# Two-layer graph network on eight cores: an order of its own for the first four graphs of the main phase

## The chip, the cores and the metric

The kernel runs on one Trainium2 chip. All 8 cores run the same program, each on 16 of the 128 graphs, without exchange between them. The metric is the device time of one execution in microseconds, that of the slowest core; smaller is better.

## What is computed

`x` holds 128 graphs of 120 nodes with 512 features; all share one adjacency matrix `adj`. Each of two layers is applied to a layer norm followed by ReLU, and its result is added to `x`.

```python
# layer 0 (N = 120 nodes, D = 512, HID = 128); U: eigenvectors of the normalized Laplacian of A
h   = relu(einsum('vn,bvd->bnd', U, features) @ W1 + b1)
x   = h @ W2 + b2
g_x   = maxpool2(conv(x, g_w, g_b)).transpose(0, 2, 1)
theta = conv(x, th_w, th_b).transpose(0, 2, 1)
phi   = maxpool2(conv(x, ph_w, ph_b))
f   = einsum('blc,bcm->blm', theta, phi)
y   = einsum('blm,bmc->blc', softmax(f), g_x).transpose(0, 2, 1)
z   = batchnorm(conv(y, wo_w, wo_b)) + x
out = einsum('nv,bvd->bnd', U, z) + z
# layer 1, per graph: zl = h @ W_lang.T, zg = h @ W_grav.T, v = h @ W_V.T
K   = w * rownorm(relu(cos(zl, zl)) * adj) + (1 - w) * rownorm(exp(-dist2(zg) / 2s^2) * adj)
out = (K @ v) @ W_O.T
```

## The kernel before

In its first part, up to about 570 us, each core solves the eigenproblem of the shared adjacency matrix. Beside that it prepares the weights and makes the front product `y_all` of its 16 graphs, so that the main phase begins with the eigenvectors `u`.

The main phase treats the graphs in four groups ("quads") of four. `body(t, ...)` is written out for each engine: 16 slots per group, and `stages(slot, ...)` says which step of which graph stands in a slot. Each engine has one strict program order, and semaphores join the engines. While group t goes through layer 0 of the reference (`layer1` in the code), group t - 1 goes through layer 1 of the reference (`layer2`). So in the first group, `body(0, 0, True, False, False)`, there is only `layer1` work.

The steps of `layer1` for graph i, with the lines of the profile:

- 0: TensorE multiplies `y_all` by `u` (L1398), ScalarE makes `hid` (L1545).
- 1: TensorE multiplies `hid` by `w2` into bank bB (L1404), VectorE adds the bias and writes `xo` (L1633).
- 2: TensorE makes the `ph` product into bC (L1409) and the `g` product into bD (L1412); VectorE takes the pairwise maxima `phi` (L1636) and `gp` (L1639).
- 3: TensorE makes `psi` (L1415) and `gt` (L1420, into bB); ScalarE copies both out (L1548, L1550).
- 4: TensorE makes the scores into bD and bE (L1427), VectorE the row maxima `nmax` (L1644), ScalarE the exponentials with their sums (L1555), VectorE the reciprocal (L1648) and the scaling of `prob` (L1651).
- 5: TensorE transposes `prob` (L1437), VectorE copies one half of it (L1655), ScalarE the other (L1560).
- 6: TensorE multiplies `prob_t` and `gt` into bB, called wy here (L1447), VectorE makes `zt` (L1658).
- 7: TensorE multiplies `zt` by `ut_i` into bC (L1454); VectorE adds `x` (L1663), makes the statistics (L1665 to L1670), waits for GpSimd's power (L1376) and makes the shift (L1672).

In the first group TensorE's order is: step 0 of graph i, step 4 of graph i - 1, 16 products on idle data (L58, from `warm_products`), step 1 of graph i, step 5 and step 6 of graph i - 1, step 2 of graph i, step 7 of graph i - 1, step 3 of graph i. Steps 4 to 7 of the fourth graph stand in the first slots of the second group, with the first transposes of the second layer (L1472) and its products (L1459). ScalarE's `relu` of graphs 0 and 1 of the group (L1594) stands in slots 9 and 13.

Of the kernel before, what the change touches and what calls it, by code (L numbers as in the profile page):

```python
# [7 lines left out]
ACT = mybir.ActivationFunctionType  # L8
AX = mybir.AxisListType
# [6 lines left out]
B, N, D = 128 // CORES, 120, 512  # L16
HID = 128
P = 128
# [27 lines left out]
WARM_COLUMNS = 256  # L46
WARM_TAIL, WARM_END, WARM_SOFTMAX, WARM_LAST = 12, 4, 16, 12

# [797 lines left out]

AHEAD_FIRST, AHEAD_FIRST_ALONE = (1,), (0, 1)

# [55 lines left out]
RELU_SLOT = [9, 13]  # L904
LATE_STEPS = ["grav", "mix"]
assert VECTOR_SLOT["inv_l"] <= PART_SLOT["RL", 0] and VECTOR_SLOT["lang"] <= VECTOR_SLOT["diag_g"]

# [65 lines left out]
def build(nc, x, adj, w, out):  # L973
    with ExitStack() as ctx:
# [313 lines left out]
        phi, gp = sb("phi", [HID, MP]), sb("gp", [HID, MP])  # L1288
        psi, gt = sb("psi", [N + 1, MP]), sb("gt", [P, MC, N])
        nmax, psum_, rsum = (sb(n, [P, LC]) for n in ("nmax", "psum_row", "rsum"))  # L1290
# [26 lines left out]
        with ExitStack() as own:  # L1317
# [5 lines left out]

            def quads(body):

                def run(eng):
                    body(0, 0, True, False, False)
                    body(1, 1, True, True, False)
                    for t in range(2, QUADS):
                        body(t, t % 2, True, True, True)  # L1330
                    body(QUADS, 0, False, True, True)
                    body(QUADS + 1, 1, False, False, True)
                return run

            def stages(slot, first, second):

                i, c = slot // HALF, slot % HALF
                behind, ahead = [(i - 1, HALF + c)] * (first if i else second), [(i, c)] * first
                return ahead + behind if c in (AHEAD_FIRST if second else AHEAD_FIRST_ALONE) else behind + ahead

            @block.sync
            def _(sp):
# [18 lines left out]

                quads(body)(sp)

# [3 lines left out]
            @block.gpsimd  # L1367
            def _(pool):
                def body(t, par, first, second, third):
                    for slot in range(SLOTS):  # L1370
                        for i, s in stages(slot, first, second):
                            if s == 7:

                                n = t * QUAD + (i + 1)
                                pool.wait_ge(L["eps"], n)
                                nc.gpsimd.tensor_tensor(rs2[par if i >= 0 else 1 - par][:, i % QUAD:i % QUAD + 1], ve2[:, :],  # L1376
                                                        keep.half_power[0:N, 0:1], ALU.pow).then_inc(L["rstd"], 1)
                        if second and "diag_l" in vector_steps(slot):
# [5 lines left out]

                quads(body)(pool)

            @block.tensor
            def _(pe):
                def layer1(t, par, i, s, first):
# [15 lines left out]
                    elif s == 2:  # L1405
# [3 lines left out]
                        nc.tensor.matmul(bC[:, :], ph_t[:, :], xo[:, :], start=True, stop=True).then_inc(L["ph"], 1)  # L1409
                        if not (begun and i == 0):  # L1410
                            pe.wait_ge(L["ptc0"], m)
                        nc.tensor.matmul(bD[:, :], g_t[:, :], xo[:, :], start=True, stop=True).then_inc(L["g"], 1)  # L1412
                    elif s == 3:
                        pe.wait_ge(L["phi"], n)
                        nc.tensor.matmul(bA[0:N + 1, 0:MP], th[:, :], phi[:, :], start=True, stop=True).then_inc(L["psi_ps"], 1)  # L1415
                        pe.wait_ge(L["gp"], n)
                        if not (begun and i == 0):
                            pe.wait_ge(L["z"], m)
# [4 lines left out]
                    elif s == 4:  # L1423
                        pe.wait_ge(L["psi"], n)
                        for c in range(LC):
# [3 lines left out]
                            if c % 2:  # L1429
                                last.then_inc(L["f0" if c < 2 else "f1"], 1)  # L1430
                        if begun:
                            warm_products(nc, keep.idle, rot[2], WARM_SOFTMAX)
                    elif s == 5:
# [6 lines left out]
                    elif s == 6:  # L1440
                        for mc in range(MC):
                            pe.wait_ge(L[f"ptc{mc}"], n)
                            if mc == 0:
                                pe.wait_ge(L["gt"], n)
                                if first:
                                    pe.wait_ge(L["xo"], t * QUAD + (i + 2))
                            last = nc.tensor.matmul(bB[0:N, :], gt[:, mc, :], probt[:, mc, :],  # L1447
                                                    start=(mc == 0), stop=(mc == MC - 1))
# [13 lines left out]
                def layer2(p, part, t):  # L1462
# [61 lines left out]
                    if part == PARTS[p] - 1:  # L1524
                        last.then_inc(full[bank.of(p)], 1)

                def body(t, par, first, second, third):
                    for slot in range(SLOTS):
# [4 lines left out]

                quads(body)(pe)

            @block.scalar
            def _(act):
                A = nc.scalar.activation

                def layer1(t, i, s):  # L1540
# [5 lines left out]
                    elif s == 3:  # L1546
                        act.wait_ge(L["psi_ps"], n)
                        A(psi[:, :], bA[0:N + 1, 0:MP], ACT.Copy).then_inc(L["psi"], 1)  # L1548
                        act.wait_ge(L["gt_ps"], n)
                        A(gt[:, :, :], bB[:, 0:MC * N].rearrange("p (c n) -> p c n", c=MC), ACT.Copy).then_inc(L["gt"], 1)  # L1550
                    elif s == 4:
# [37 lines left out]
                def relu(q, par, i, turn):  # L1589

                    act.wait_ge(L["shift"], q * QUAD + (i + 1))
                    if turn is not None:
                        bank.wait_full(act, f"T{(i - 2) % QUAD}", turn)
                    A(h2[:, i % 2, :], x1[par][:, i, :], ACT.Relu, bias=sh2[par][:, i:i + 1],  # L1594
                      scale=rs2[par][:, i:i + 1]).then_inc(M["h"], 1)

                def body(t, par, first, second, third):
                    for slot in range(SLOTS):
# [8 lines left out]
                        if first and slot in RELU_SLOT:  # L1607
                            relu(t, par, RELU_SLOT.index(slot), t if second else None)
                        if second and "dist" in vector_steps(slot):
                            act.wait_ge(M["dist"], t)  # L1610
                            A(tc[:, :, :], tc[:, :, :], ACT.Exp, scale=gate[0:N, 6:7]).then_inc(M["exp"], 1)

                quads(body)(act)

            @block.vector
            def _(dve):
# [8 lines left out]
                def layer1(t, par, i, s):  # L1625

                    n = t * QUAD + (i + 1)
                    xo = xos[i % 2]
                    if i < 0:
# [4 lines left out]
                    elif s == 2:  # L1634
# [3 lines left out]
                        dve.wait_ge(L["g"], n)  # L1638
                        V.tensor_reduce(gp[:, :], bD[:, :].rearrange("p (m a) -> p m a", a=2), AX.X, ALU.max)\  # L1639
                            .then_inc(L["gp"], 1)  # L1640
                    elif s == 4:
                        for k, bk in enumerate((bD, bE)):
                            dve.wait_ge(L[f"f{k}"], n)
                            V.tensor_reduce(nmax[:, 2 * k:2 * k + 2], bk[:, :].rearrange("p (c m) -> p c m", c=2), AX.X,  # L1644
                                            ALU.max, negate=True).then_inc(L[f"max{k}"], 1)
                        dve.wait_ge(L["exp0"], n * 2)
                        dve.wait_ge(L["exp1"], n * 2)
# [12 lines left out]
                    elif s == 7:  # L1660
                        dve.wait_ge(L["uz"], n)
                        dve.wait_ge(s_xin[par][i], t * 8 + (8 if par else 16))
                        V.tensor_tensor(x1[par][:, i, :], bC[0:N, :], x1[par][:, i, :], ALU.add).then_inc(L["x1"], 1)  # L1663
                        dve.wait_ge(L["x1"], n)
                        V.bn_stats(st2[:, :], x1[par][:, i, :]).then_inc(L["stats"], 1)  # L1665
# [100 lines left out]
                def residual(p, t, par):  # L1766
# [4 lines left out]
                        .then_inc(free[bank.of(p)], 1)  # L1771

                def body(t, par, first, second, third):
                    for slot in range(SLOTS):
                        for i, s in stages(slot, first, second):
                            layer1(t, par, i, s)
                        for p in complete_in(slot, second, third):
                            if p[0] == "T":
# [8 lines left out]

                quads(body)(dve)

# [35 lines left out]
```

## Time and profile before

| quantity | value |
|---|---|
| median of 3 runs | 929.95 us (928.69 to 931.15) |
| the profiled execution | 929.55 us |
| its span, slowest core (6) | 927.4 us |
| spans of all cores | 919.4 to 927.4 us |
| TensorE products busy | 766.3 us, 83% |
| VectorE busy | 707.0 us, 76% |
| ScalarE busy | 336.4 us, 36% |
| GpSimd busy | 208.1 us, 22% |

The span runs from the first to the last instruction of a core; the device time has some us more around it. Busy shares are averages over parts with different limits: most of VectorE's time lies in the eigensolver. All times of rows are microseconds from the start of the span. In a timeline the number in brackets is the engine's idle time before the instruction and what ended it. A product with 32-bit operands takes two passes, so "x2" is one product.

### The profile page before, as it was taken

The numbers are of one execution on the slowest core, as the hardware profiler recorded it, in microseconds if no ns is written. First come the engines' busy times: TensorE is split into PE (matmuls) and PEld (weight loads), VectorE is DVE, ScalarE is ACT, GpSimd is POOL, SyncE is SP. The second block draws the span as 40 slices with busy tenths as digits, with TensorE's granted clock in tenths as the row PEclk, the third lists the DMA queues.
The fourth block names the chain that finished last, engine by engine and source line by source line (L and its number), as shares of the span: only waits on it lengthen the run. The fifth ranks groups of instructions, "written<-read, shape, count | busy, mean of one in ns | idle before, by whom it ended". The sixth has DMA issues, their size and how long they took to land. (4 is left out here: it accounts for less than half of the span.)

```text
span 927.4 us, 15949 instructions; the slowest of 8 cores (919.4 to 927.4 us)
## 1 busy us (share of the span) xinstructions
PE 766.3 (83%) x3934; PEld 537.0 (58%) x3934; DVE 707.0 (76%) x4874; ACT 336.4 (36%) x1057; POOL 208.1 (22%) x712
## 2 busy tenths in 40 slices
PE   0699999999999995756447757889989988998897
PEld 0576666666777774444333343555766766676574
DVE  1589999999999998989999996565467447645614
ACT  0244444444444443324330250342325324232431
POOL 0245555554444443121210020000000000000000
PEclk9769999999999998757557955999999999999999
DMA  9300000000000000102000003000001100200101
GB/s 173 88 2 1 2 2 2 1 2 2 2 2 2 2 1 2 46 0 92 0 1 1 0 1 85 1 0 1 1 1 33 54 1 1 86 1 1 42 1 43
DMA packets 11222, 18.08 MB, mean 19 GB/s; under 512 B 2441, under 2 KB 3075, under 8 KB 11131
## 3 DMA queue, kind: packets, MB, share of 16 engines
q1 hardware_dynamic: 11131, 17.07, 7.0%
q8 instruction: 32, 0.52, 0.3%
q14 instruction: 59, 0.48, 0.2%
HBM read 13.14 MB, written 3.93 MB: 18 GB/s over the span
## 5 line engine op out<-in xcount | busy, mean ns | idle before, releaser
L58 PE MATMUL hh_warm<-idle 128*128 128x256 bf16 x610 | 112.3, 286 | 20.8 <-DVE junk L308 20.8
L58 PEld LDWEIGHTS hh_warm<-idle 128*128 128x128 bf16 x610 | 52.3, 102 | 38.9 <-DVE junk L308 21.1
L641 DVE SCALAR_TENSOR_TENSOR pivot_table<-q_inv,fold_noff,pivot_table 120x12 f32<-120x12 f32 (+1 forms) x354 | 68.7, 236 | 0.0
L287 ACT ACTIVATE y_scaled<-hh_y,off_and_ab_inv 120x119 f32<-120x119 f32 (+58 forms) x118 | 36.7, 311 | 74.7 <-DVE junk_y L370 74.7
L268 PE MATMUL hh_matrix<-u_row,vn_row 1*120 1x120 f32 x236 | 56.6, 320 | 8.1 <-DVE u_row L390 5.2
L1376 POOL TENSOR_TENSOR rs<-ve,half_power 120x1 f32<-120x1 f32 x16 | 8.8, 548 | 242.1 <-DVE ve L1670 242.1
L636 DVE RECIPROCAL q_inv<-pivot_table 120x12 f32<-120x12 f32 (+1 forms) x354 | 59.6, 209 | 0.1
L279 ACT ACTIVATE hh_c_norm<-hh_c_s,half_power 120x1 f32<-120x1 f32 x118 | 34.8, 295 | 61.7 <-DVE junk L336 61.7
L252 PE MATMUL hh_y<-mat_a,hh_c_xcol 120*120 120x120 f32 x236 | 55.9, 320 | 1.2 <-POOL hh_c_xcol L223 1.2
L268 PEld LDWEIGHTS hh_matrix<-u_row,vn_row 1*120 1x120 f32 x236 | 34.3, 183 | 38.9 <-DVE u_row L390 38.9
L215 POOL TENSOR_TENSOR qt<-qt,q_add 120x120 f32<-120x120 f32 x118 | 53.0, 449 | 15.2 <-ACT q_add L297 8.4
L1073 PE MATMUL front_y<-w,front_ht 128*120 128x128 f32 x128 | 32.9, 438 | 18.5 <-ACT front_ht L1058 18.5
L252 PEld LDWEIGHTS hh_y<-mat_a,hh_c_xcol 120*120 120x120 f32 x236 | 34.9, 187 | 19.1 <-ACT mat_a L293 10.7
L264 PE MATMUL hh_matrix<-mat_a,ident 120*120 120x120 f32 x236 | 45.4, 275 | 0.0
L269 PE MATMUL hh_matrix<-vn_row,u_row 1*120 1x120 f32 x236 | 44.8, 270 | 0.0
L1555 ACT ACTIVATE prob<-bank,nmax 128x256 f32<-128x256 f32 x64 | 29.4, 472 | 36.0 <-DVE nmax L1644 36.0
L1073 PEld LDWEIGHTS front_y<-w,front_ht 128*120 128x120 f32 x128 | 28.0, 316 | 24.2 <-ACT front_ht L1058 24.2
L297 ACT ACTIVATE q_add<-hh_r,hh_c_vcn 120x120 f32<-120x120 f32 x118 | 41.8, 355 | 0.2
L293 ACT ACTIVATE mat_a<-hh_matrix 120x118 f32<-120x118 f32 (+58 forms) x118 | 25.9, 220 | 41.7 <-PE hh_matrix L269 41.7
L1447 PE MATMUL bank<-prob_t,gt 128*120 128x512 f32 x64 | 32.4, 631 | 7.9 <-DVE prob_t L1655 7.9
L221 POOL TENSOR_TENSOR hh_c_alpha<-row_even,nudges 120x1 f32<-120x1 f32 x59 | 22.0, 372 | 63.9 <-DVE row_even L387 35.6
L1184 PE MATMUL w_t<-wo_full_t,raw 128*128 128x512 f32 x64 | 31.5, 637 | 4.8 <-ACT wvo_hi L1208 2.7
(459 smaller groups left out, 2207.3 us busy)
## 6 DMA issues: line engine op xcount, KB each, us to landing
front_x<-in_x SPq DMA_DIRECT2D x1, 3840.0 KB, 23.7
x<-in_x SPq DMA_DIRECT2D x16, 240.0 KB, 4.0
out<-x SPq DMA_DIRECT2D x16, 240.0 KB, 2.5
raw<-in_L_gnn_W_lang SPq DMA_DIRECT2D x1, 1024.0 KB, 6.4
raw<-in_L_gnn_W_grav SPq DMA_DIRECT2D x1, 1024.0 KB, 7.0
raw<-in_L_gnn_W_O SPq DMA_DIRECT2D x1, 1024.0 KB, 7.0
raw<-in_L_gnn_W_V SPq DMA_DIRECT2D x1, 1024.0 KB, 9.5
w<-in_L_gnn_W SPq DMA_DIRECT2D x2, 256.0 KB, 24.3
```

Of the source, the lines that this page charges most:

```text
L58: nc.tensor.matmul(bank[:, 0:WARM_COLUMNS], idle[:, 0:P], idle[:, 0:WARM_COLUMNS], start=True, stop=True)
L215: G.tensor_tensor(qt[:, :], qt[:, :], q_add[:, :], ALU.subtract).then_inc(hh["qt"], 1)
L252: nc.tensor.matmul(ps_y[0:N, 0:N], c["xcol"][:, 0:1].to_broadcast([N, N]), mat[:, 0:N], start=True, stop=True).then_inc(hh["y"], 1)
L264: nc.tensor.matmul(ps_m[0:N, 0:N], ident[0:N, 0:N], mat[:, 0:N], start=True, stop=False)
L268: nc.tensor.matmul(ps_m[0:N, 0:N], vn_row[:, :], u_row[:, 0:N], start=False, stop=False)
L269: nc.tensor.matmul(ps_m[0:N, 0:N], u_row[:, :], vn_row[:, 0:N], start=False, stop=True).then_inc(hh["upd"], 1)
L279: A(c["norm"][:, :], c["s2"][:, :], ACT.Sqrt, bias=keep.half_power[0:N, 4:5]).then_inc(hh["norm"], 1)
L287: A(ys[:, rest], ps_y[0:N, rest], ACT.Copy, scale=pair_inv[:, 0:1]).then_inc(hh["ys"], 1)
L297: A(q_add[:, :], ps_r[0:N, 0:N], ACT.Copy, scale=c["vcn"][:, 0:1]).then_inc(hh["qm"], 1)
L636: V.reciprocal(qinv[g][:, 0:per], table[:, i - 1, part[g]]).then_inc(s_inv[g], 1)
L641: V.scalar_tensor_tensor(table[:, i, part[g]], qinv[g][:, 0:per], fold_e2[:, i - 1:i], table[:, i, part[g]], ALU.mult, ALU.add).then_inc(s ...
L1073: last = nc.tensor.matmul(front.yb[0:N, 0:HID], htf[:, c, :], w1[:, c, :], start=(c == 0), stop=(c == DC - 1))
```

## The change

The first group gets an order of its own, `opening`, in place of `body(0, ...)`.

TensorE's order in it is: step 0 of graph i, step 4 of graph i - 1, step 7 of graph i - 2, steps 1 and 2 of graph i, step 5 of graph i - 1, step 3 of graph i, step 6 of graph i - 1; and step 7 of graph 2 at the end. The products on idle data in step 4 are gone. VectorE's step 4 is split into the maxima and "scale", its step 7 into the sum and "stats", so that steps of other graphs can stand between the halves. In the opening the `g` product is written to the bank `rot[0]`, which the second layer uses later, and doesn't wait for the copy of the transposes; `gt` has two tiles in turn; step 6 waits until the next graph's `gt` is copied out of bB, and step 3 no longer waits for `zt`. ScalarE's `relu` of graph 0 stands in the last round, that of graph 1 at its end. The order of all later groups stays.

```diff
-WARM_TAIL, WARM_END, WARM_SOFTMAX, WARM_LAST = 12, 4, 16, 12
+WARM_TAIL, WARM_END, WARM_LAST = 12, 4, 12
...
-AHEAD_FIRST, AHEAD_FIRST_ALONE = (1,), (0, 1)
+AHEAD_FIRST = (1,)
...
+LATER_STEP = {4: "scale", 7: "stats"}
...
-        psi, gt = sb("psi", [N + 1, MP]), sb("gt", [P, MC, N])
+        psi, gts = sb("psi", [N + 1, MP]), [sb(f"gt{i}", [P, MC, N]) for i in range(2)]
...
-            def quads(body):
+            def quads(body, opening):
...
                 def run(eng):
-                    body(0, 0, True, False, False)
+                    opening(eng)
                     body(1, 1, True, True, False)
                     for t in range(2, QUADS):
...
-                return ahead + behind if c in (AHEAD_FIRST if second else AHEAD_FIRST_ALONE) else behind + ahead
+                return ahead + behind if c in AHEAD_FIRST else behind + ahead
...
-                quads(body)(sp)
+                quads(body, lambda eng: None)(sp)
...
+                def opening(eng):
+                    for i in range(QUAD - 1):
+                        scale(0, 0, i)
...
                             if s == 7:
-                                n = t * QUAD + (i + 1)
-                                pool.wait_ge(L["eps"], n)
-                                nc.gpsimd.tensor_tensor(rs2[par if i >= 0 else 1 - par][:, i % QUAD:i % QUAD + 1], ve2[:, :],
-                                                        keep.half_power[0:N, 0:1], ALU.pow).then_inc(L["rstd"], 1)
+                                scale(t, par, i)
...
-                quads(body)(pool)
+                quads(body, opening)(pool)
...
@@ -1407,14 +1417,15 @@
                         if not (begun and i <= 1):
                             pe.wait_ge(L["x1"], t * QUAD + (i - 1))
                         nc.tensor.matmul(bC[:, :], ph_t[:, :], xo[:, :], start=True, stop=True).then_inc(L["ph"], 1)
-                        if not (begun and i == 0):
+                        if not begun:
                             pe.wait_ge(L["ptc0"], m)
-                        nc.tensor.matmul(bD[:, :], g_t[:, :], xo[:, :], start=True, stop=True).then_inc(L["g"], 1)
+                        nc.tensor.matmul((rot[0] if begun else bD)[:, :], g_t[:, :], xo[:, :], start=True, stop=True)\
+                            .then_inc(L["g"], 1)
                     elif s == 3:
                         pe.wait_ge(L["phi"], n)
                         nc.tensor.matmul(bA[0:N + 1, 0:MP], th[:, :], phi[:, :], start=True, stop=True).then_inc(L["psi_ps"], 1)
                         pe.wait_ge(L["gp"], n)
-                        if not (begun and i == 0):
+                        if not begun:
                             pe.wait_ge(L["z"], m)
                         for c in range(MC):
                             last = nc.tensor.matmul(bB[:, c * N:(c + 1) * N], gp[:, c * P:(c + 1) * P], wo_t[:, :],
@@ -1428,8 +1439,6 @@
                                                     start=True, stop=True)
                             if c % 2:
                                 last.then_inc(L["f0" if c < 2 else "f1"], 1)
-                        if begun:
-                            warm_products(nc, keep.idle, rot[2], WARM_SOFTMAX)
...
                             if mc == 0:
-                                pe.wait_ge(L["gt"], n)
+                                pe.wait_ge(L["gt"], n + 1 if begun else n)
                                 if first:
                                     pe.wait_ge(L["xo"], t * QUAD + (i + 2))
-                            last = nc.tensor.matmul(bB[0:N, :], gt[:, mc, :], probt[:, mc, :],
+                            last = nc.tensor.matmul(bB[0:N, :], gts[i % 2][:, mc, :], probt[:, mc, :],
                                                     start=(mc == 0), stop=(mc == MC - 1))
                         last.then_inc(L["wy"], 1)
...
+                def opening(eng):
+                    for i in range(QUAD):
+                        layer1(0, 0, i, 0, True)
+                        if i:
+                            layer1(0, 0, i - 1, 4, True)
+                        if i >= 2:
+                            layer1(0, 0, i - 2, 7, True)
+                        for s in (1, 2):
+                            layer1(0, 0, i, s, True)
+                        if i:
+                            layer1(0, 0, i - 1, 5, True)
+                        layer1(0, 0, i, 3, True)
+                        if i:
+                            layer1(0, 0, i - 1, 6, True)
+                    layer1(0, 0, QUAD - 2, 7, True)
...
-                quads(body)(pe)
+                quads(body, opening)(pe)
...
-                        A(gt[:, :, :], bB[:, 0:MC * N].rearrange("p (c n) -> p c n", c=MC), ACT.Copy).then_inc(L["gt"], 1)
+                        A(gts[i % 2][:, :, :], bB[:, 0:MC * N].rearrange("p (c n) -> p c n", c=MC), ACT.Copy).then_inc(L["gt"], 1)
...
+                def opening(eng):
+                    for i in range(QUAD):
+                        layer1(0, i, 0)
+                        if i:
+                            layer1(0, i - 1, 4)
+                        if i == QUAD - 1:
+                            relu(0, 0, 0, None)
+                        if i:
+                            layer1(0, i - 1, 5)
+                        layer1(0, i, 3)
+                    relu(0, 0, 1, None)
...
                         if first and slot in RELU_SLOT:
-                            relu(t, par, RELU_SLOT.index(slot), t if second else None)
+                            relu(t, par, RELU_SLOT.index(slot), t)
...
-                quads(body)(act)
+                quads(body, opening)(act)
...
+                    begun = isinstance(t, int) and t == 0
...
-                        V.tensor_reduce(gp[:, :], bD[:, :].rearrange("p (m a) -> p m a", a=2), AX.X, ALU.max)\
+                        V.tensor_reduce(gp[:, :], (rot[0] if begun else bD)[:, :].rearrange("p (m a) -> p m a", a=2), AX.X, ALU.max)\
                             .then_inc(L["gp"], 1)
...
+                    elif s == "scale":
                         dve.wait_ge(L["exp0"], n * 2)
                         dve.wait_ge(L["exp1"], n * 2)
                         V.reciprocal(rsum[:, :], psum_[:, :]).then_inc(L["rsum"], 1)
...
                         V.tensor_tensor(x1[par][:, i, :], bC[0:N, :], x1[par][:, i, :], ALU.add).then_inc(L["x1"], 1)
+                    elif s == "stats":
                         dve.wait_ge(L["x1"], n)
                         V.bn_stats(st2[:, :], x1[par][:, i, :]).then_inc(L["stats"], 1)
...
+                def opening(eng):
+                    for i in range(QUAD):
+                        if i:
+                            layer1(0, 0, i - 1, 4)
+                        if i >= 2:
+                            layer1(0, 0, i - 2, 7)
+                        layer1(0, 0, i, 1)
+                        if i:
+                            layer1(0, 0, i - 1, "scale")
+                        layer1(0, 0, i, 2)
+                        if i:
+                            layer1(0, 0, i - 1, 5)
+                        if i >= 2:
+                            layer1(0, 0, i - 2, "stats")
+                        if i:
+                            layer1(0, 0, i - 1, 6)
+                    layer1(0, 0, QUAD - 2, 7)
+                    layer1(0, 0, QUAD - 2, "stats")
...
                             layer1(t, par, i, s)
+                            if s in LATER_STEP:
+                                layer1(t, par, i, LATER_STEP[s])
...
-                quads(body)(dve)
+                quads(body, opening)(dve)
```

## Rows read from the trace of the kernel before

**Rows 1.** Spans of the cores: from first to last instruction, mean granted clock.

```profile
core 6: 927.4 us, clock 0.901
```

**Rows 2.** TensorE, graphs 0 to 2: start, duration, line, count, idle before, releaser.

```profile
579.52 1.90 PE L1427 MATMUL bank<-psi,xo 121*128 121x256 f32 x8
581.25 1.91 PE L58 MATMUL bank<-idle 128*128 128x256 bf16 x16
...
592.23 1.90 PE L1427 MATMUL bank<-psi,xo 121*128 121x256 f32 x8
...
597.77 1.09 PE L1437 MATMUL bank<-ident,prob 128*128 128x128 f32 x8 [1.03 <-DVE prob L1651]
599.21 1.98 PE L1447 MATMUL bank<-prob_t,gt 128*120 128x512 f32 x4 [0.35 <-DVE prob_t L1655]
601.03 1.02 PE L1409 MATMUL bank<-xo,ph_t 121*128 121x512 f32 x2
601.89 1.02 PE L1412 MATMUL bank<-xo,g_t 121*128 121x512 f32 x2
602.93 1.09 PE L1454 MATMUL bank<-zt,ut_i 120*120 120x512 f32 x2
603.85 0.60 PE L1415 MATMUL bank<-phi,th 128*121 128x256 f32 x2
604.29 0.60 PE L1420 MATMUL bank<-wo_t,gp 128*128 128x120 f32 x4
604.92 0.48 PE L1398 MATMUL bank<-u,y_all 120*128 120x120 f32 x2
605.24 1.90 PE L1427 MATMUL bank<-psi,xo 121*128 121x256 f32 x8
```

**Rows 3.** TensorE's timeline at the start of the second group of four.

```profile
617.93 1.99 PE L1427 MATMUL bank<-psi,xo 121*128 121x256 f32 x8
...
622.59 1.12 PE L1404 MATMUL bank<-w,hid 128*120 128x512 f32 x2 [1.62 <-ACT hid L1545]
...
627.02 3.63 PE L1447 MATMUL bank<-prob_t,gt 128*120 128x512 f32 x4 [1.72 <-DVE prob_t L1655]
```

**Rows 4.** VectorE's timeline through the same graphs.

```profile
580.59 0.69 DVE L1644 TENSOR_REDUCE nmax<-bank 128x2 f32<-128x512 f32 x1 [2.27 <-PE bank L1427]
...
597.63 0.69 DVE L1633 TENSOR_TENSOR xo<-bank,b_all 120x512 f32<-120x512 f32 x1
...
601.23 0.75 DVE L1658 SCALAR_TENSOR_TENSOR zt<-bank,bn,xo 120x512 f32<-120x512 f32 x1 [2.07 <-PE bank L1447]
...
604.05 0.69 DVE L1663 TENSOR_TENSOR x<-bank,x 120x512 f32<-120x512 f32 x1 [0.42 <-PE bank L1454]
...
606.62 1.28 DVE L1644 TENSOR_REDUCE nmax<-bank 128x2 f32<-128x512 f32 x2
...
609.59 1.14 DVE L1651 TENSOR_SCALAR prob<-prob,rsum 128x256 f32<-128x256 f32 x4
```

**Rows 5.** ScalarE's timeline, graph 2, and graph 3's first exponential.

```profile
604.92 0.37 ACT L1550 ACTIVATE gt<-bank 128x240 f32<-128x240 f32 x1
...
607.34 0.47 ACT L1555 ACTIVATE prob<-bank,nmax 128x256 f32<-128x256 f32 x1 [1.54 <-DVE nmax L1644]
...
620.36 0.47 ACT L1555 ACTIVATE prob<-bank,nmax 128x256 f32<-128x256 f32 x1 [2.05 <-DVE nmax L1644]
```

**Rows 6.** Stretches: length, busy PE, PEld, DVE, ACT, POOL; clock, DMA, GB/s.

```profile
570.00:575.00 5.00, 3.77 (x6) 1.38 (x7) 1.74 (x6) 0.36 (x1) 0.00 (x0) 0.50 0.81 199
575.00:580.00 5.00, 5.00 (x15) 2.68 (x14) 1.38 (x2) 0.89 (x3) 0.00 (x0) 0.58 0.67 196
...
595.00:600.00 5.00, 3.62 (x21) 2.15 (x19) 2.61 (x7) 2.36 (x8) 0.00 (x0) 1.00 0.00 0
...
625.00:630.00 5.00, 3.28 (x7) 1.47 (x6) 2.42 (x4) 1.48 (x4) 0.00 (x0) 0.70 0.01 3
```

More of the change, by code:

```diff
@@ L1368, in _, with scale @@
             def _(pool):
+                def scale(t, par, i):
+                    n = t * QUAD + (i + 1)
+                    pool.wait_ge(L["eps"], n)
+                    nc.gpsimd.tensor_tensor(rs2[par if i >= 0 else 1 - par][:, i % QUAD:i % QUAD + 1], ve2[:, :],
+                                            keep.half_power[0:N, 0:1], ALU.pow).then_inc(L["rstd"], 1)
+                def opening(eng):
+                    for i in range(QUAD - 1):
+                        scale(0, 0, i)
                 def body(t, par, first, second, third):
```

## The prediction

> **What bounds the kernel now.** I read the spans of the cores first, then the timelines of TensorE, VectorE and ScalarE through the first four graphs and into the second group of four, and last busy time and granted clock by stretch. The profiled execution took 929.55 us. Its slowest core, 6, spans 927.4 us [rows 1], so 2.15 us lie outside the span. The median of the three runs, 929.95, is 0.4 above the profiled one, and I use it as the starting point of the forecast.
>
> The change lies in the main phase alone, from 570 us on, and in it in the first four graphs, where only `layer1` runs. There each graph waits for the one before on one ring. Write f(i) for the start of graph i's score products (line 1427). In [rows 2] f(0) is at 579.52, f(1) at 592.23, f(2) at 605.24, f(3) at 617.93 [rows 3]: steps of 12.71, 13.01 and 12.69 us. TensorE isn't full in a step. It executes 16 products that nobody reads (16 at 581.25), waits 1.03 us for the scaled probabilities (597.77) and 0.35 for their transposed copy (599.21). What ends last is the softmax: maximum, exponential, reciprocal, scaling, transpose, copy, all of one graph with no other graph inside. Behind f(3) the second group of four has its own order, which the diff doesn't touch, and there the same waits are filled with `layer2`.
>
> **The change, part by part.** The walk of one step in the new order, from f(i-1) as 0, with durations from TensorE's rows [rows 2], each the distance from one start to the next. Score products 1.73 (579.52 to 581.25). The product with ut_i of graph i-2, 0.92 (602.93 to 603.85): until 2.65. Its own input is ready: its z was made in the last step. The product of hid(i) with w2, two passes of 0.86 (as 601.03 to 601.89), until 3.51, its result at 2.65 + 1.02 = 3.67. VectorE adds the bias in 0.69 [rows 4] and ends at 4.41. Before it stand the maxima, which start at 1.07 (580.59 less 579.52) and take 1.28, and the sum x1(i-2), 0.69, whose product is done at 2.82: they end at 3.5, so nothing holds it up. TensorE waits 0.95 us here, in place of 1.03. The two products of ph and g, 0.86 each, run from 4.46 to 6.18. The scaled probabilities of i-1 are ready at 5.8: the exponentials start 0.72 behind the maxima (606.62 to 607.34) [rows 4, 5], at 1.79, and the scaling could start 2.25 later (607.34 to 609.59), at 4.04; the new order puts the bias addition before the reciprocal, so it's about 4.65, the reciprocal's 0.2 being part of the 2.25, and the scaling takes 1.14. So the eight transposes start at once, 6.18 to 7.11 (597.77 takes 1.09, of which 0.93 is issue). psi takes 0.44 (603.85 to 604.29), until 7.55. The four products for gt give their result 0.60 later, at 8.15. ScalarE copies it in 0.37 [rows 5], and the wy products wait for it until 8.62. That is a new wait: in the old order they read the gt of their own graph, made long before; now they overwrite the bank that holds the next graph's gt, so they wait for its copy. The ptc copies are not later: VectorE makes phi, gp and the copy back to back until 7.9. wy takes 1.82 (599.21 to 601.03), until 10.44, and the product with u 0.32 (604.92 to 605.24), until 10.76. So a full step takes 10.76 in place of 13.01.
>
> The first step has no ut_i product: 10.76 - 0.92 = 9.84 in place of 12.71. The third has an end of its own: wy's result is at 8.62 + 1.98 = 10.60, VectorE makes zt in 0.75 [rows 4] until 11.40, and the ut_i product of graph 2 runs 11.45 to 12.37 before f(3): 12.37 in place of 12.69. Sum: 9.84 + 10.76 + 12.37 = 32.97 in place of 38.41. f(3) comes 5.44 us earlier, at 612.49.
>
> Part of it is given back at once. VectorE makes the maxima of graph 3 only after x1(2) and its statistics. That chain takes 2.57 from x1 to the first maximum (604.05 to 606.62), the GpSimd power in it, for which VectorE waits. The old order started x1(2) before f(3); the new one can start it at 11.45 + 1.12 (602.93 to 604.05) = 12.57 of the step, 612.69. The maxima then start at 615.26, 2.8 after f(3) in place of 1.7, and the exponentials, 0.72 later, at 615.98 in place of 620.36. Gain: 4.38 us. From there on ScalarE's order is that of before: exponentials, hid(4), the copies of `layer2`'s transposes. TensorE's product after hid(4) (622.59) and wy(3) (627.02) [rows 3] hang on it, so both come 4.4 earlier, and everything behind is a row of waits and full TensorE stretches whose lengths don't change. The stores and the loads of group 2 move with it.
>
> Parts costed at nothing. g's product into its own bank: in the new order it stands before the transposes of graph i-1, while bD still holds that graph's scores; with a bank of its own it waits for nothing (this is inside the walk). Statistics after the ptc copy: 1.9 of VectorE (2.57 less the 0.69 of the sum) between 7.9 and wy's result at 10.6, so 0.8 of cover is left; without it the excess would go into every step. ScalarE's two relu calls: between the exponentials, which end by 4, and the copy at 7.2 there is room for 0.8; the second has no reader before the transposes behind f(3). The second gt tile costs memory alone. SyncE's queue has no order of its own here: its loads are issued before the first product. GpSimd has the three powers of before, in the same sequence. Without the idle products 48 instructions leave TensorE; in the old order they covered 1.75 us of waiting per graph, and their price returns only through the clock.
>
> **The clock.** It was at half rate, 1.2 GHz, before 575 with TensorE busy 3.77 of 5 us, and rose in the stretch 575 to 580, where TensorE was busy for all of it and before the first idle product at 581.25; with 3.62 of 5 us busy, 595 to 600, it stayed at full rate, 2.4 GHz [rows 6]. In the new order two waits, 0.95 and 8.62 - 8.00 = 0.62 us, stand in a step of 10.76, so TensorE works 0.85 of it; the old order has 1.38 of waiting in 13.01, 0.89 of work, but its worst stretch of the rows has less than the new order's mean. So I expect full rate up to f(3). After f(3) it's less safe. The old order has waits of 1.62 and 1.72 us there [rows 3], and behind them the clock fell (0.70 over 625 to 630) [rows 6]. The fall cost about 1.65 us: wy(3) took 3.63 in place of 1.98 [rows 2, 3]. In the new order TensorE reaches the first of these waits 5.4 earlier and leaves it only 4.4 earlier, so it waits about 1.62 + 1.06 = 2.7 us. A fall is likelier, but it may come before the wy products, where the path runs through ScalarE and VectorE and slow transposes would be hidden. From both sides: a gain of 1.65 (no harm from the clock any more) to a loss of 1.65 (one harmful fall more than now). I take zero, as core 6, which sets the time, has already paid once.
>
> The Trainium skill ("TensorE: Matmul & The Clock Gate", section "A second HAM failure mode: psum-queue depth-cycling") tells of a kernel whose clock went up and down because TensorE idled briefly between groups of matmuls. That speaks against taking the idle products out. By it the clock would not hold in the opening, which is the slower rival below; the trace so far doesn't agree, since the pauses of 1.03 and 0.35 us in each step left it at full rate.
>
> **The rivals.** (a) Forecast: 4.4 us gained, 929.95 - 4.4 = 925.5, with the uncertainty of the clock 923.9 to 927.2. Chance 0.6.
> (b) The harm after f(3) goes altogether, as the fall comes at a harmless place: 4.4 + 1.65 = 6.0, 923.9; with the other falls of later stretches placed luckily too, down to 923. For it speaks that core 6 loses its fall; against it that the time is the largest of eight cores. Chance 0.15.
> (c) The gain is given back behind the opening: a fall more, at the wy products and again in the stretch after, 929.95 - 4.4 + 1.65 to 3.3 = 927.2 to 928.9. For it: the longer wait of 2.7 us. Against: the path isn't TensorE's there. Chance 0.18.
> (d) Slower: without the idle products the clock falls inside the opening. TensorE has 1.73 + 0.92 + 0.86 + 1.72 + 0.93 + 0.44 + 0.45 + 1.82 + 0.32 = 9.2 us of work per graph; at half rate each graph at a low clock costs 9.2 more. One such graph gives 925.5 + 9.2 = 934.7, three give 953. It decides from 4.4 us of work, about half a graph, at half rate. Against it: full rate at 3.62 of 5 us busy. Chance 0.07.
> That the change doesn't do what it says I fold into (c): the order is written out for every engine, so the only way is a wait that holds ph and g behind the scaling, and the walk shows ph starting 1.3 us before the scaling ends.
>
> **How the numbers follow.** The likeliest is (a), 925.5. Cases (a), (b) and most of (c) lie between 923.2 and 928.2; outside are (d), the slow end of (c) and a lucky (b). 0.3% is 2.8 us, about what a measurement of this kernel can tell from no change; so faster means under 927.15. Faster: (a) 0.59, (b) 0.15: 0.74. Same: (c) and the rest of (a): 0.19. Slower: 0.07.
>
> **What would show it.** Right: f(1) to f(2) about 10.8 us apart, wy of each graph released by ScalarE's gt copy (line 1550 before), f(3) 33 us behind f(0), its maxima 2.8 us after it, the granted clock 1.00 from 580 to f(3). Wrong: the step at 12 or more, with transposes waiting for the scaling again; PEclk under 1 in the opening; wy(3) not 4.4 earlier than 627.02 against the start of the main phase. The start of the main phase differs between cores and runs, so it has to be subtracted first.

## The result and the profile after

| quantity | before | after |
|---|---|---|
| median device time | 929.95 us (7 runs) | 924.03 us (7 runs) |
| range of the runs | 926.0 to 931.15 | 923.47 to 925.36 |
| ratio after to before, 95% interval | | 0.9954 (0.9935 to 0.9973) |
| profiled execution | 929.55 us | 925.14 us |
| its span, slowest core | 927.4 us (core 6) | 923.0 us (core 4) |

The kernel is faster: by the ratio 929.95 x 0.0046 = 4.3 us, between 2.5 and 6.0 by the interval. The medians stand 5.9 apart. The forecast was 925.5. In some executions (one of six and two of eight in two of the experiments below) the cores of one die run at a lower clock and take longer, and medians and ratios are those of the other runs.

The head of the page after, slowest core:

```profile
span 923.0 us, 15850 instructions; the slowest of 8 cores (915.0 to 923.0 us)
PE 760.3 (82%) x3886; PEld 533.4 (58%) x3886; DVE 706.1 (76%) x4874; ACT 336.2 (36%) x1057; POOL 208.3 (23%) x712
```

TensorE has 48 products fewer (3886 in place of 3934) and every other engine has the same work. TensorE's timeline in the opening, core 4; the columns are those of [rows 2]:

```profile
580.40 1.90 PE L1438 MATMUL bank<-psi,xo 121*128 121x256 f32 x8
...
590.18 1.90 PE L1438 MATMUL bank<-psi,xo 121*128 121x256 f32 x8
591.92 1.02 PE L1463 MATMUL bank<-zt,ut_i 120*120 120x512 f32 x2
592.78 1.02 PE L1414 MATMUL bank<-w,hid 128*120 128x512 f32 x2
594.59 1.12 PE L1419 MATMUL bank<-xo,ph_t 121*128 121x512 f32 x2 [0.78 <-DVE xo L1671]
595.55 1.02 PE L1422 MATMUL bank<-xo,g_t 121*128 121x512 f32 x2
596.41 1.04 PE L1446 MATMUL bank<-ident,prob 128*128 128x128 f32 x8
597.28 0.59 PE L1426 MATMUL bank<-phi,th 128*121 128x256 f32 x2
597.72 0.60 PE L1431 MATMUL bank<-wo_t,gp 128*128 128x120 f32 x4
598.82 1.95 PE L1456 MATMUL bank<-prob_t,gt 128*120 128x512 f32 x4 [0.51 <-issue]
600.61 0.38 PE L1408 MATMUL bank<-u,y_all 120*128 120x120 f32 x2
600.82 1.90 PE L1438 MATMUL bank<-psi,xo 121*128 121x256 f32 x8
...
612.25 1.12 PE L1463 MATMUL bank<-zt,ut_i 120*120 120x512 f32 x2 [0.84 <-DVE zt L1697]
613.21 1.89 PE L1438 MATMUL bank<-psi,xo 121*128 121x256 f32 x8
...
618.93 1.12 PE L1414 MATMUL bank<-w,hid 128*120 128x512 f32 x2 [2.79 <-ACT hid L1570]
...
623.36 1.98 PE L1456 MATMUL bank<-prob_t,gt 128*120 128x512 f32 x4 [1.72 <-DVE prob_t L1694]
```

The line of the scores (1427 before) is 1438 here. f(0), f(1), f(2) and f(3) are at 580.40, 590.18, 600.82 and 613.21: steps of 9.78, 10.64 and 12.39 us in place of 12.71, 13.01 and 12.69 [rows 2, 3]. The transposes (596.41) follow the g product without a pause, where the old order waited 1.03 us for the scaling. Two pauses are left in a step, 0.78 for the bias addition and 0.51 ahead of wy. The same stretch on VectorE and then on ScalarE:

```profile
599.57 0.16 DVE L1712 SCALAR_TENSOR_TENSOR sh<-mv,rs 120x1 f32<-120x1 f32 x1 [0.66 <-POOL rs L1376]
600.81 0.75 DVE L1697 SCALAR_TENSOR_TENSOR zt<-bank,bn,xo 120x512 f32<-120x512 f32 x1 [1.08 <-PE bank L1456]
...
613.41 0.69 DVE L1702 TENSOR_TENSOR x<-bank,x 120x512 f32<-120x512 f32 x1 [1.21 <-PE bank L1463]
...
615.98 1.28 DVE L1682 TENSOR_REDUCE nmax<-bank 128x2 f32<-128x512 f32 x2
```

```profile
598.35 0.37 ACT L1575 ACTIVATE gt<-bank 128x240 f32<-128x240 f32 x1
...
616.69 0.47 ACT L1580 ACTIVATE prob<-bank,nmax 128x256 f32<-128x256 f32 x1 [5.48 <-DVE nmax L1682]
```

The statistics of the graph before end (599.57 + 0.16) 1.08 us ahead of zt, so they are hidden. Behind f(3) the maxima start only at 615.98, 2.77 us after it, as they stand behind the statistics of graph 2. ScalarE has waited for them.

The start of the main phase differs by up to 8.5 us between cores, so from here on distances are counted from f(0) of the same core. They are worked out from the timelines of all eight cores of each profile. e(3) is the first exponential of graph 3, w(3) the start of its wy, f(4) and f(8) the score products of graphs 4 and 8.

| from f(0), us | before | after |
|---|---|---|
| f(3) | 38.41 | 32.81 |
| e(3) | 40.8, all cores | 36.3, all cores |
| w(3) | 47.5, all cores | 42.95, all cores |
| f(4) | 53.2 (5 cores), 54.9 (1, 3, 6) | 48.7 (0, 2, 4, 6), 50.3 to 50.5 (1, 3, 5, 7) |
| f(8), mean of the cores | 134.1 | 130.05 |
| last instruction, mean of the cores | 347.5 | 343.3 |

So 4.54 us are gained up to e(3), the same on every core, and they reach w(3) whole. In the mean over the cores 4.2 are left at the end. What differs between cores in between is the clock. Busy times and clock in stretches of the kernel after, cores 4, 1 and 6 in turn; the columns are those of [rows 6]:

```profile
595.00:600.00 5.00, 4.49 (x21) 2.84 (x20) 3.82 (x12) 1.24 (x3) 0.55 (x1) 1.00 0.00 0
...
615.00:620.00 5.00, 2.21 (x13) 1.20 (x11) 2.80 (x11) 3.31 (x12) 0.55 (x1) 1.00 0.00 0
```

```profile
615.00:620.00 5.00, 3.74 (x14) 2.55 (x14) 3.19 (x9) 4.26 (x11) 0.00 (x0) 0.75 0.00 0
620.00:625.00 5.00, 4.42 (x7) 1.95 (x7) 1.79 (x3) 1.03 (x2) 0.00 (x0) 0.56 0.00 0
```

```profile
610.00:615.00 5.00, 3.48 (x13) 2.56 (x14) 2.85 (x8) 4.28 (x13) 0.00 (x0) 0.73 0.00 0
```

In the opening the clock is full. Behind f(3), core 4 keeps it in spite of pauses of 2.79 and 1.72 us. Core 1 falls, and its wy(3), at 620.60, is slow. Core 6 falls too, but ahead of its wy(3), which starts at 615.94; its w(3) and f(4) are those of core 4, so that fall costs nothing. Cores 0 and 2 do as core 6, cores 3, 5 and 7 as core 1, so seven of the eight cores fall and four pay for it. Core 1's transposes and wy:

```profile
617.38 1.84 PE L1446 MATMUL bank<-ident,prob 128*128 128x128 f32 x8
...
620.60 3.77 PE L1456 MATMUL bank<-prob_t,gt 128*120 128x512 f32 x4 [0.58 <-DVE prob_t L1694]
```

### The profile page after: what moved, and what is told of

It is laid out like the page before. It is cut to its first block and busy times, and to the rows that moved or that the text cites. A ratio compares the mean times of both kernels' runs of the same rounds, so it can differ in the third digit from the quotient of the medians.

```text
span 923.0 us, 15850 instructions; the slowest of 8 cores (915.0 to 923.0 us)
## 1 busy us (share of the span) xinstructions
PE 760.3 (82%) x3886; PEld 533.4 (58%) x3886; DVE 706.1 (76%) x4874; ACT 336.2 (36%) x1057; POOL 208.3 (23%) x712
## 5 line engine op out<-in xcount | busy, mean ns | idle before, releaser
L264 PEld LDWEIGHTS hh_matrix<-mat_a,ident 120*120 120x120 f32 x236 | 35.5, 192 | 0.0
```

What stands on the lines that cost most here:

```text
L264: nc.tensor.matmul(ps_m[0:N, 0:N], ident[0:N, 0:N], mat[:, 0:N], start=True, stop=False)
```

## The experiments

The theory: the length of a step is a ring, softmax of one graph and products of the next, and the change shortens it by placing ph and g inside the softmax. The main rivals: that the gain is the TensorE work that was removed, or that it's the split of VectorE's steps. All distances are from f(0).

**The old order without its idle products.**

```diff
-                        if begun:
-                            warm_products(nc, keep.idle, rot[2], WARM_SOFTMAX)
```

> The old order with the 16 idle products per graph taken out and nothing else. Distances are from f(0), the start of graph 0's score products, on each core. My theory (the ring through the softmax sets the step, the order inside it is what the change gains by): the idle products stood in a wait, so f(3) stays at 38.4 us and the first exponential of graph 3 at 40.8, as in the kernel before, if the clock holds; the pauses of TensorE grow from 1.03 to about 2.9 us per step, and each step in which the clock falls for it costs up to 1.7 us. Rival (the gain comes from the TensorE work that was removed, 3 x 1.75 = 5.2 us): exponential of graph 3 at about 35.6.

Measured: e(3) at 44.7 to 46.0, where the kernel before has 40.8, and 935.33 us in its one run. Steps on core 4: 14.33, 14.23 and 13.77. TensorE's timeline of core 4 there, and its stretches:

```profile
578.94 1.09 PE L1435 MATMUL bank<-ident,prob 128*128 128x128 f32 x8 [2.48 <-DVE prob L1649]
580.38 3.60 PE L1445 MATMUL bank<-prob_t,gt 128*120 128x512 f32 x4 [0.35 <-DVE prob_t L1653]
...
593.56 1.69 PE L1435 MATMUL bank<-ident,prob 128*128 128x128 f32 x8 [2.78 <-DVE prob L1649]
595.18 3.02 PE L1445 MATMUL bank<-prob_t,gt 128*120 128x512 f32 x4
```

```profile
575.00:580.00 5.00, 2.52 (x13) 1.41 (x11) 3.44 (x9) 1.93 (x8) 0.00 (x0) 1.00 0.00 0
580.00:585.00 5.00, 4.65 (x8) 2.03 (x8) 1.20 (x3) 0.60 (x1) 0.00 (x0) 0.66 0.00 0
585.00:590.00 5.00, 4.95 (x21) 3.29 (x20) 3.64 (x10) 1.12 (x3) 0.55 (x1) 1.00 0.00 0
```

The removed work brings nothing: the rival that promised 35.6 is out. In the second step the pause ahead of the transposes grows from 1.03 to 2.78 us, by just the 1.75 that the idle products had filled. The granted clock falls in every step on every core, and what stands behind the pause is slow: wy takes 3.60 in place of 1.98 in the first step, in the second the transposes 1.69 in place of 1.09 and wy 3.02. So the idle products were worth 3.9 us or more to the old order.

The Trainium skill ("TensorE: Matmul & The Clock Gate", section "A second HAM failure mode: psum-queue depth-cycling") tells of a clock that goes down and up because TensorE idles briefly between groups of products. This trace agrees: the clock goes from 1.00 to 0.66 and back to 1.00 within one step in these rows.

**The new order with the idle products put back.**

```diff
+                        if begun:
+                            warm_products(nc, keep.idle, rot[2], 16)
```

> The changed kernel with the 16 idle products put back behind each score product of the opening. My theory: in the new order nothing hides them, since the product with ut_i, the bias addition and ph and g stand behind them on TensorE, so each step grows by about 1.75: f steps near 11.5, 12.4 and 14.1 in place of 9.8, 10.6 and 12.4, the exponential of graph 3 at about 41.5 in place of 36.3 and no better than before the change (40.8). Rival (the idle products are covered in the new order too, the order alone brings the gain): 36.3 to 37. Clock: 1.00 throughout the opening by both.

Measured: steps of 11.53, 12.39 and 14.13, e(3) at 41.54 on all cores, 931.81 us in one run. Core 4:

```profile
588.50 1.91 PE L58 MATMUL bank<-idle 128*128 128x256 bf16 x16
590.25 1.02 PE L1465 MATMUL bank<-zt,ut_i 120*120 120x512 f32 x2
591.11 1.02 PE L1414 MATMUL bank<-w,hid 128*120 128x512 f32 x2
592.92 1.13 PE L1419 MATMUL bank<-xo,ph_t 121*128 121x512 f32 x2 [0.78 <-DVE xo L1673]
```

The idle products push everything behind them by 1.75 us and the pause of 0.78 stays. So neither half of the change brings the gain alone:

| e(3) from f(0) | idle products in | idle products out |
|---|---|---|
| old order | 40.8 | 44.7 to 46.0 |
| new order | 41.5 | 36.3 |

**ph and g back behind the transposes.** One part of the order is undone, on TensorE as shown and on VectorE likewise.

```diff
-                        for s in (1, 2):
-                            layer1(0, 0, i, s, True)
+                        layer1(0, 0, i, 1, True)
                         if i:
                             layer1(0, 0, i - 1, 5, True)
+                        layer1(0, 0, i, 2, True)
                         layer1(0, 0, i, 3, True)
```

> The changed kernel with one part undone: on TensorE and on VectorE the products ph and g of the next graph, and their maxima, stand behind the transposes and the copy of the graph before, as in the old order; the rest of the new order stays. My theory (these 1.7 us of TensorE and 1.4 of VectorE inside the softmax are what the change gains by): they return to the path together with the 1.9 us pause, f steps near 11.9, 12.5 and 14.1 and the exponential of graph 3 at about 42, no better than before the change (40.8). Rival (the gain comes from the split steps of VectorE and from the earlier product of hid(i) with w2): exponential below 38. Pauses near 2 us come back, so the clock may fall too, which adds up to 1.7 per step.

Measured: e(3) at 45.5 to 46.9, 936.88 us in one run. Core 5:

```profile
599.22 1.09 PE L1446 MATMUL bank<-ident,prob 128*128 128x128 f32 x8 [2.05 <-DVE prob L1690]
600.15 1.80 PE L1419 MATMUL bank<-xo,ph_t 121*128 121x512 f32 x2
```

The pause ahead of the transposes is back, with 2.05 us, and the clock falls behind it (ph takes 1.80 in place of 1.02). Cores 0 and 7 had no slow product in the second step; it took 12.48 us there, as worked out, against 10.64. The third step of cores 4 and 6 took 14.2, worked out as 14.1. The other steps are 1.4 to 1.9 longer than worked out, as much as a fall costs, and the first step is among these on every core. Without the falls e(3) would, as worked out, still be near 42 and not below 38, so the rival, that the split steps of VectorE and the earlier hid product bring the gain, is out. What this run keeps, g's own bank, the split steps and the earlier ut_i product, wasn't taken out piece by piece.

**The statistics of graph 2 behind the maxima of graph 3.**

```diff
                     layer1(0, 0, QUAD - 2, 7)
-                    layer1(0, 0, QUAD - 2, "stats")
...
                             layer1(t, par, i, s)
+                            if isinstance(t, int) and t == 1 and i < 0 and s == 4:
+                                layer1(0, 0, QUAD - 2, "stats")
```

> The changed kernel with one thing moved: VectorE makes the statistics of graph 2 behind the maxima of graph 3, not ahead of them. My theory (1.15 us of the opening's gain is given back because those maxima stand behind the statistics and GpSimd's power): maxima start 1.07 us behind f(3) in place of 2.8, exponential of graph 3 at 34.5 in place of 36.3 from f(0), wy(3) at about 41.2 in place of 42.96, and the whole execution 1.7 us shorter than the changed kernel's, about 922.3. Rival (relu of graph 2, which needs the statistics, or the copies on ScalarE take its place): wy(3) gains under 0.5 us.

Measured: steps as after the change, e(3) at 34.60, w(3) at 41.26 on all cores: 1.69 earlier than with the change alone. Median 922.9 us of 5 runs, ratio to the kernel before 0.9927 (0.9901 to 0.9953). That interval overlaps the one of the change alone, so the 1.7 us are shown by the distances and not by the device time. VectorE of core 6:

```profile
613.52 0.69 DVE L1682 TENSOR_REDUCE nmax<-bank 128x2 f32<-128x512 f32 x1 [0.17 <-PE bank L1438]
...
614.99 0.68 DVE L1705 BATCH_NORM_STATS2 stats<-x 120x6 f32<-120x512 f32 x1
```

So the order of these two was what gave back the 1.06 us between the gain at f(3), 5.60, and that at e(3), 4.54; the other 0.6 us the old order had lost there too. relu of graph 2 doesn't take its place, as w(3) gains the same 1.7.

**wy in a bank of its own.**

```diff
-                                pe.wait_ge(L["gt"], n + 1 if begun else n)
+                                pe.wait_ge(L["gt"], n)
...
-                            last = nc.tensor.matmul(bB[0:N, :], gts[i % 2][:, mc, :], probt[:, mc, :],
+                            last = nc.tensor.matmul((rot[1] if begun else bB)[0:N, :], gts[i % 2][:, mc, :], probt[:, mc, :],
...
-                        V.scalar_tensor_tensor(zt[:, :], bB[0:N, :], bn[:, 6:7], xo[0:N, :], ALU.add, ALU.add)\
+                        V.scalar_tensor_tensor(zt[:, :], (rot[1] if begun else bB)[0:N, :], bn[:, 6:7], xo[0:N, :], ALU.add, ALU.add)\
```

> The changed kernel with wy of the opening in a bank of its own, so that it no longer waits for the copy of the next graph's gt. My theory (that new wait is the last one of the step, 0.5 us of TensorE's idle time plus what stands behind it): TensorE goes from gt to wy at once, steps 9.25, 10.05 and 11.8 in place of 9.78, 10.64 and 12.39, exponential of graph 3 at about 34.6 in place of 36.3, execution about 1.7 us shorter than the changed kernel's. Rival (VectorE's copy of the transposes, ready at nearly the same time, ends last): steps stay within 0.15 us of the changed kernel's.

Measured: steps of 9.07, 9.90 and 11.65, e(3) at 34.11 on all cores, 2.2 earlier than with the change alone. Median 922.2 us of 6 runs, ratio to the kernel before 0.9929 (0.9904 to 0.9954), which again overlaps the interval of the change alone. TensorE of core 1, then VectorE:

```profile
593.83 0.60 PE L1431 MATMUL bank<-wo_t,gp 128*128 128x120 f32 x4
594.27 1.88 PE L1456 MATMUL bank<-prob_t,gt 128*120 128x512 f32 x4
```

```profile
595.69 0.16 DVE L1712 SCALAR_TENSOR_TENSOR sh<-mv,rs 120x1 f32<-120x1 f32 x1 [0.66 <-POOL rs L1376]
596.19 0.75 DVE L1697 SCALAR_TENSOR_TENSOR zt<-bank,bn,xo 120x512 f32<-120x512 f32 x1 [0.35 <-PE bank L1456]
```

wy follows the gt products at once. The pause of 0.51, which the profile puts down to "issue", was the wait for ScalarE's copy; with the change alone that copy ends at 598.35 + 0.37 = 598.72, and wy starts at 598.82. A step gains 0.7, more than the pause that the profile counts from the end of the last gt product, since wy now starts 0.44 behind the start of the gt products in place of 1.10. Of the cover over the statistics 0.35 us is left.

**Both edits together.**

> The changed kernel with both edits: the statistics of graph 2 behind the maxima of graph 3, and wy of the opening in its own bank. My theory (two separate waits, one in each step and one at the end): the gains add. Steps 9.07, 9.90, 11.65 as with the bank alone, exponential of graph 3 at 34.11 - 1.70 = 32.4 from f(0), wy(3) at 39.1, execution about 3.5 to 4 us under the changed kernel's, near 920.3. Rival (after one of them the same next limit holds both): no earlier than 34.0.

Measured: e(3) at 32.41 and w(3) at 39.08 on all cores, so the gains add. Median 919.39 us of 6 runs, ratio to the kernel before 0.9901 (0.9884 to 0.9919). This version beats both kernels: its interval lies clear of that of the change alone (0.9935 to 0.9973). The pauses of TensorE behind f(3), core 6:

```profile
612.29 1.12 PE L1414 MATMUL bank<-w,hid 128*120 128x512 f32 x2 [1.10 <-ACT hid L1570]
...
616.72 1.98 PE L1456 MATMUL bank<-prob_t,gt 128*120 128x512 f32 x4 [1.17 <-DVE prob_t L1694]
```

And wy(3) of core 2, with the same pause:

```profile
611.95 3.66 PE L1456 MATMUL bank<-prob_t,gt 128*120 128x512 f32 x4 [1.17 <-DVE prob_t L1694]
```

wy(3) is slow on cores 2 and 7, and partly on 0 and 4 (2.33 us). With the statistics alone moved the pauses behind f(3) are the same, 1.10, 0.63 and 1.17, and wy(3) took 1.98 on all eight cores. So shorter pauses don't keep the clock up by themselves.

**Idle products in the second group's waits.** The changed kernel with

```diff
                             layer2(p, part, t)
+                            if t == 1 and p in ("T1", "T2"):
+                                warm_products(nc, keep.idle, rot[2], 22 if p == "T1" else 12)
```

> The changed kernel with idle products in the two waits of TensorE at the start of the second group: 22 behind the transposes of graphs 0 and 1 (2.4 us in a wait of 2.79), 12 behind those of graph 2 (1.3 us in a wait of 1.72). My theory (four of the eight cores lose 1.7 to 1.9 us here since the clock falls in these waits): wy(3) stays at 42.96 from f(0), and f(4), the next graph's score products, comes at 48.66 on every core, where the changed kernel has 50.3 to 50.5 on four of them; the execution, which the slowest core sets, gains 0 to 1. Rival (those four are late for another reason, or the idle products delay the path): some cores stay at 50 or all are later than 48.7.

Measured: f(4) at 48.66 on all eight cores, w(3) unchanged. Core 5:

```profile
613.70 2.57 PE L58 MATMUL bank<-idle 128*128 128x256 bf16 x22
616.65 1.12 PE L1414 MATMUL bank<-w,hid 128*120 128x512 f32 x2 [0.38 <-ACT hid L1572]
```

So the late f(4) of four cores was the clock, as in the theory. But the median is 923.78 us of 6 runs, ratio 0.9956 (0.9941 to 0.9972), that of the change alone. By f(8) the mean over the cores is 129.9, against 130.05 after the change, though at f(4) it was 48.66 against 49.57. The 0.9 us that were saved are nearly gone four graphs later, and the traces show where. With the change alone the products of line 1509, in the second layer, are slow on cores 0, 2 and 6, which hadn't been slowed at wy(3), and fast on the four cores that had and on core 4. Core 0, then core 1:

```profile
666.22 1.96 PE L1509 MATMUL bank<-work_a,ones 120*120 120x480 f32 x2 [0.38 <-DVE gram_l L1766]
```

```profile
673.78 1.07 PE L1509 MATMUL bank<-work_a,ones 120*120 120x480 f32 x2 [0.38 <-DVE gram_l L1766]
```

Core 1 comes 1.87 us later to this place than core 0 (from f(0)) and is 0.44 later behind it. With the idle products these same products are slow on seven of the eight cores. So the fall that was saved at wy(3) came back there; why it did isn't shown.

## Why the prediction was right, and where it was off

- The step. Worked out 10.76, measured 10.64. The first step, 9.84, was 9.78, the third, 12.37, was 12.39. f(3) was to come 5.44 earlier and came 5.60. The terms that were off are small and partly cancel: the ut_i product takes 0.86 where nothing makes it wait, not 0.92, the first of ph and g 0.96 and not 0.86, and the product with u 0.21 and not 0.32. The wait for the bias is as worked out, ph starting 1.81 behind the hid product; the 0.95 of the prediction counts from the last issue and the 0.78 of the profile from the product's end, so the "in place of 1.03" beside it compared two ways of counting.
- The new wait at wy. It was read from the code, with wy 1.07 behind the start of the gt products; measured 1.10. The sign that was announced, wy released by ScalarE's copy, isn't in the profile, which says "issue"; the bank of its own shows that this is what wy waited for.
- What is given back. The maxima of graph 3 were put at 2.8 behind f(3) and stand at 2.77. The first pause of TensorE behind f(3) was put at about 2.7 and is 2.79. Moving the statistics gives 1.69.
- The sum. Gain at e(3): 4.38 worked out, 4.54 measured; at the end 4.3 by the ratio. w(3) hangs on e(3) as said: it is 6.66 behind it in both kernels (627.02 - 620.36, 623.36 - 616.69 = 6.67). Behind w(3) the lengths do change, by the clock: the mean gain over the cores is 4.3 at f(4), 4.1 at f(8) and 4.2 at the end.
- The clock in the opening. Full on all cores, so the slower rival didn't come about. The old order without idle products shows that the worry was earned. My reason was the share of time in which TensorE works. The new order has both a higher share and shorter pauses, 0.8 and 0.5 against 2.5 to 2.8, and the runs don't tell which of the two kept the clock up.
- The clock behind f(3). I said that a fall was likelier and took zero for its net cost, with 1.65 to both sides. Four cores are slowed in place of three, by 1.7 to 1.9 us, and the slowest core of the profile isn't among them. A harmless fall, which I held possible, is there on cores 0, 2 and 6. The price of a fall was right; the zero was a guess between two sides, and that it came out is in part luck. The profiled spans show it: from f(0) to the end the slowest core before (6, slowed at wy(3)) takes 347.9 us and the slowest after (4, not slowed) 342.6, 5.3 less, and f(0) comes 0.9 later on the latter. The 4.4 between the spans is the difference of the two.
- Costed at nothing: the statistics had 0.8 of cover by my count and have 1.08; relu and the second gt tile cost nothing that shows, though neither was tried apart.

The step that I didn't see is on the side of the kernel before: I took the idle products as filling that could go, "their price returns only through the clock", without asking what they had been worth. They were worth 3.9 us, and in the new order they would have cost 5.2 (41.54 - 36.29). The removal and the order need each other.

## What to carry to other kernels

When a chain of one item sets the length of a step, walk the ring with the durations of the trace, each engine's order written out, and place the next item's work where the chain leaves the main engine waiting; a pause on another engine's order (statistics ahead of maxima, a shared bank) shows in the same walk and is worth an edit of its own. Filler products that hold the clock are an answer to a pause: they pay while the pause is there and cost their full length once real work fills it. Clock falls move when the timing moves, so judge such a change by distances on each core, not by the slowest core of one profile.

## What the runs showed of the hardware

With pauses of 2.48 to 2.79 us in each step the granted clock fell in every step on all cores, and the wy products behind the pause were slow (3.60 against 1.98 in the first step of core 4). In the new order's opening, with pauses of 0.78 and 0.51, it stayed full on every core. With the same pauses of 2.79 and 1.72 us behind f(3), core 4 kept the full clock, cores 0, 2 and 6 fell without harm and cores 1, 3, 5 and 7 lost 1.7 to 1.9 us. With pauses of 1.10, 0.63 and 1.17 there, no core had a slow wy(3) with the statistics moved, and four had with both edits. Keeping the clock up at wy(3) moved the fall to the products of line 1509 and didn't shorten the whole: 923.78 against 924.03 us.
